# Dense inputs' part of the first top layer: per tile into the accumulation, or once for all tiles and added by VectorE

### Which function is being tuned?

```python
e = jnp.stack([tbl_0[ids[:, 0]], ..., tbl_25[ids[:, 25]]], axis=1)     # 512 x 26 x 32
x1 = jnp.einsum('bik,bjk,hij->bhk', e, e, W1) + b1[None, :, None]
x2 = jnp.einsum('bik,bjk,hij->bhk', x1, e, W2) + b2[None, :, None]
z = jnp.sum(jnp.concatenate([x1, x2], axis=1), axis=-1)                # 512 x 256
h = jnp.concatenate([z, dense_ctx], axis=1)                            # dense_ctx: 512 x 16
h = jnp.maximum(h @ W_top1 + b_top1, 0.0)                              # 272 x 512
h = jnp.maximum(h @ W_top2 + b_top2, 0.0)                              # 512 x 256
y = h @ W_top3
```

### Which lines change?

The dense inputs are loaded four times side by side, each copy followed by columns of ones, and turned by four transposes into 128 rows: four quadrants of 32 rows that hold the same 17 rows of use. The weights' 17 rows lie in the matching quadrant for each of the four output blocks. Four matmuls of 512 columns, one from each quadrant into a PSUM bank of its own, give the dense part of all tiles; ScalarE stores it in `dense_h`. This stands in the prologue, behind `pick_rows(3)`. In each tile VectorE adds it to the PSUM result and writes `h1_sb`, on which ScalarE then applies the relu in place.

```diff
-        dense_sb = sb("dense_sb", [P, TILES, DENSE])
-        denseT = sb("denseT", [32, TILES, P])
+        dense_sb = stack[:, :, :, :].rearrange("p l c r -> p (l c r)")[:, 0:TILES * P].rearrange(
+            "p (t m d) -> p t m d", t=TILES, m=MID1)
+        denseT = sb("denseT", [P, TILES, P])
+        dense_h = sb("dense_h", [P, MID1, TILES, P])
...
-        dense_ps = ring[1]
+        dense_ps = ring[0]
...
-                sp.dma_start(dense_sb[:, :, :], dense_ctx.rearrange("(t p) f -> p t f", p=P)).then_inc(s_dense, 16)
-                sp.dma_start(wt1d[0:DENSE, :], w_top1[2 * P:2 * P + DENSE, :]).then_inc(s_top, 16)
-                sp.dma_start(wt1d[DENSE:DENSE + 1, :], b_top1.rearrange("(a n) -> a n", a=1)).then_inc(s_top, 16)
+                sp.wait_ge(s_ones, 1)
+                for m in range(1, MID1):
+                    sp.dma_start(dense_sb[:, :, m, 0:DENSE],
+                                 dense_ctx.rearrange("(t p) f -> p t f", p=P)).then_inc(s_dense, 16)
+                sp.dma_start(dense_sb[:, :, 0, 0:DENSE], dense_ctx.rearrange("(t p) f -> p t f", p=P)).then_inc(s_dense, 16)
+                for m in range(MID1):
+                    sp.dma_start(wt1d[m * K:m * K + DENSE, :],
+                                 w_top1[2 * P:2 * P + DENSE, m * P:(m + 1) * P]).then_inc(s_top, 16)
+                    sp.dma_start(wt1d[m * K + DENSE:m * K + DENSE + 1, :],
+                                 b_top1[m * P:(m + 1) * P].rearrange("(a n) -> a n", a=1)).then_inc(s_top, 16)
...
+            def relu1(t):
+                for g in range(HALVES if t == LAST else 1):
+                    ms = slice(g * M_HALF, (g + 1) * M_HALF if t == LAST else MID1)
+                    act.wait_ge(s_pre, t + g + 1)
+                    nc.scalar.activation(h1_sb[:, ms, :], h1_sb[:, ms, :],
+                                         ACT.Relu).then_inc(s_h1, 1 if t == LAST else HALVES)
...
+            act.wait_ge(s_dense_pe, 1)
+            nc.scalar.copy(denseT[:, :, :].rearrange("d t (b q) -> d t q b", q=QUADS),
+                           dense_ps[:, :].rearrange("d (t q b) -> d t q b", t=TILES, q=QUADS)).then_inc(s_denseT, 1)
             copy_turned(0, 1)
...
             copy_picked(3)
+            act.wait_ge(s_dense_h_pe, 1)
+            for m in range(MID1):
+                nc.scalar.copy(dense_h[:, m].rearrange("p t b -> p (t b)"), ring[m][:, :]).then_inc(s_dense_h, 1)
...
+            nc.vector.memset(dense_sb[:, :, :], 1.0).then_inc(s_ones, 1)
             ones_of(0)
...
-            nc.vector.memset(denseT[:, :, :], 1.0)
...
+            def add_dense(t):
+                for g in range(HALVES if t == LAST else 1):
+                    ms = range(g * M_HALF, (g + 1) * M_HALF if t == LAST else MID1)
+                    dve.wait_ge(s_h1_pe, MID1 * t + ms[-1] + 1)
+                    if t >= 1:
+                        dve.wait_ge(s_h2_pe, MID2 * t)
+                    if g == 0:
+                        dve.wait_ge(s_dense_h, MID1)
+                    nc.vector.tensor_tensor(h1_sb[:, ms[0]:ms[-1] + 1, :],
+                                            h_ps[g][:, 0:len(ms) * P].rearrange("p (m b) -> p m b", b=P),
+                                            dense_h[:, ms[0]:ms[-1] + 1, t, :], ALU.add).then_inc(s_pre, 1)
...
             for t in range(1, TILES):
                 features_of(t)
+                add_dense(t - 1)
+            add_dense(LAST)
...
+            def dense_turned():
+                pe.wait_ge(s_dense, 16 * MID1)
+                pe.wait_ge(s_own, len(own_banks) - 1)
+                for u in range(TILES):
+                    last = nc.tensor.transpose(dense_ps[:, u * P:(u + 1) * P],
+                                               dense_sb[:, u].rearrange("p m d -> p (m d)"), ident[:, :])
+                last.then_inc(s_dense_pe, 1)
+            def dense_products():
+                pe.wait_ge(s_top, TOP_DMAS)
+                turned(pe, EARLY)
+                for m in range(MID1):
+                    rows = slice(m * K, m * K + DENSE + 1)
+                    last = nc.tensor.matmul(ring[m][:, :], wt1d[rows, :], denseT[rows, :, :].rearrange("d t b -> d (t b)"),
+                                            start=True, stop=True)
+                last.then_inc(s_dense_h_pe, 1)
...
-                for m in range(MID1):
-                    nc.tensor.matmul(h1_at(t, m), wt1d[0:DENSE + 1, m * P:(m + 1) * P], denseT[0:DENSE + 1, t, :],
-                                     start=(m in firsts), stop=False, skip_group_check=True)
...
+            dense_turned()
             group_rows(0)
...
             pick_rows(3)
+            dense_products()
```

More of the change, by code:

```diff
@@ L124, in dlrm_cin_tower @@
         bias_z = sb("bias_z", [P, 2])
-        dense_sb = sb("dense_sb", [P, TILES, DENSE])
-        denseT = sb("denseT", [32, TILES, P])
+        dense_sb = stack[:, :, :, :].rearrange("p l c r -> p (l c r)")[:, 0:TILES * P].rearrange(
+            "p (t m d) -> p t m d", t=TILES, m=MID1)
+        denseT = sb("denseT", [P, TILES, P])
+        dense_h = sb("dense_h", [P, MID1, TILES, P])
         wt1 = sb("wt1", [P, 2, TOP1])
-        wt1d = sb("wt1d", [DENSE + 1, TOP1])
+        wt1d = sb("wt1d", [P, P])
         wt2 = sb("wt2", [P, MID1, TOP2])
@@ L193, in dlrm_cin_tower @@
         s_denseT = sem("s_denseT")
+        s_ones = sem("s_ones")
+        s_dense_h_pe = sem("s_dense_h_pe")
+        s_dense_h = sem("s_dense_h")
+        s_pre = sem("s_pre")
         s_fieldsT = sem("s_fieldsT")
@@ L287, in dlrm_cin_tower @@
         assert len(turn_ps) == len(turn_banks)
-        dense_ps = ring[1]
+        dense_ps = ring[0]
+        TOP_DMAS = 16 * (2 * MID1 + 4)
         def turned(eng, upto):
@@ L434, in _ @@
                     copy_turned(LATE, len(turn_banks))
[L435 to L441, removed]
                     act.wait_ge(s_w1s, 1)
-                    act.wait_ge(s_top, 96)
+                    act.wait_ge(s_top, TOP_DMAS)
                 if t >= 1:
@@ L449, in _ @@
                     if t >= 1 and n == 0:
-                        relu1(t - 1, range(HALVES))
+                        relu1(t - 1)
                     if t >= 1 and n == 2:
@@ L462, in _ @@
             copy_z(LAST, 1)
-            relu1(LAST, range(HALVES))
+            relu1(LAST)
             relu2(LAST, range(MID2))
@@ L791, in turn @@
                         pe.wait_ge(s_other, OTHER_HALF)
+                        pe.wait_ge(s_denseT, 1)
                     if n == EARLY:
@@ L808, in moments @@
                         turned(pe, EARLY)
-                    if t == 1 and n == 0:
-                        pe.wait_ge(s_denseT, 1)
+                    if t == 0 and n < SLOTS:
+                        pe.wait_ge(s_dense_h, 2 * (n + 1))
                     if c == 0:
@@ L862, in contract @@
                     turn(LATE, len(turn_banks))
[L863 to L866, removed]
                 pe.wait_ge(s_lin, LINS * (t + 1))
@@ L871, in contract @@
                 add(1, s_terms + [(bsumT[:, :], mom_l[:, XG - 1, :])], False, True).then_inc(s_z_pe, 1)
+            def dense_turned():
[13 more added lines that the diff above has]
+                last.then_inc(s_dense_h_pe, 1)
             def hidden1(t):
-                if t == 0:
-                    pe.wait_ge(s_top, 96)
-                    pe.wait_ge(s_denseT, 1)
                 if t >= 1:
@@ L889, in hidden1 @@
                         last = nc.tensor.matmul(h1_at(t, m), wt1[:, k, m * P:(m + 1) * P], z_sb[:, k, :],
-                                                start=False, stop=(k == 1), skip_group_check=True)
+                                                start=(k == 0 and m in firsts), stop=(k == 1),
+                                                skip_group_check=True)
                         if k == 1:
```

### What did one profiled run look like?

One profiled execution on the slowest core, in us unless ns is written; L12 is line 12 of the kernel. 1 busy time (PEld: TensorE's weight loads), 2 busy tenths in 40 slices (PEclk: granted clock), 3 DMA queues, 4 the chain that ended last, 5 costly groups with the idle time before them and its releaser, 6 DMA issues.

```text
span 161.4 us, 3358 instructions
## 1 busy us (share of the span) xinstructions
PE 153.0 (95%) x1324; PEld 143.0 (89%) x1324; DVE 89.0 (55%) x276; ACT 72.4 (45%) x162; POOL 93.1 (58%) x95
## 2 busy tenths in 40 slices
PE   6779999899999999699999999999999999999994
PEld 5669986359999999589999999999999999999992
DVE  5994378997988999992069069002934920000000
ACT  3557522333368927023579003357900345790022
POOL 4778777787878777787777778777772000000000
PEclk9999999999999999999999999999999999999999
DMA  5969311001001111000111100110110000000000
GB/s 115 393 118 266 87 14 14 10 8 19 11 12 16 14 14 16 12 12 12 17 12 12 16 12 12 15 14 12 12 16 8 0 4 0 0 4 0 0 0 1
DMA packets 6362, 5.38 MB, mean 33 GB/s; under 512 B 3398, under 2 KB 5818, under 8 KB 6220
## 3 DMA queue, kind: packets, MB, share of 16 engines
q1 hardware_dynamic: 3532, 3.74, 7.8%
q0 software_dynamic: 2816, 1.45, 7.0%
HBM read 5.18 MB, written 0.00 MB: 32 GB/s over the span
## 4 chain that ended last, share of the span: by engine, by line
PE 73%; DVE 21%; issue 2%; DMA 1%; ACT 0%; DVEq 0%
PE ring_ps L820 29%; PE z_ps L847 19%; PE h_ps L889 5%; DVE stack L687 5%; DVE coef L660 4%; PE h_ps L901 3%; DVE mom L508 3%; PE ring_ps L733 3%; PE h_ps L884 3%; DVE feat L604 3%; PE z_ps L764 2%; PE h_ps L749 2%; DVE diag L590 2%; DVE feat L565 2%; PE ring_ps L798 1%
## 5 line engine op out<-in xcount | busy, mean ns | idle before, releaser
L329 POOL DMA_INDIRECT rows_sb<-in_tbl_dram,ids_sb x88 | 92.3, 1048 | 28.1 <-issue 26.5
L820 PE MATMUL ring_ps<-diag,feat 128*109 128x108 f32 x512 | 51.6, 260 | 1.7 <-DVE diag L590 1.7
L820 PEld LDWEIGHTS ring_ps<-diag,feat 128*109 128x109 f32 x512 | 50.4, 176 | 2.5 <-issue 2.5
L604 DVE TENSOR_TENSOR feat<-feat 128x728 f32<-128x728 f32 x32 | 28.3, 911 | 0.4
L346 ACT COPY mom<-ring_ps 109x448 f32<-109x448 f32 x32 | 17.0, 532 | 22.4 <-PE ring_ps L820 22.2
L847 PE MATMUL z_ps<-mom,coef_x 91*128 91x128 f32 x208 | 23.9, 276 | 0.0
L565 DVE STREAM_TRANSPOSE feat<-rows_sb 128x416 f32<-128x416 f32 (+2 forms) x12 | 7.3, 643 | 29.8 <-DMA rows_sb<-in_tbl_dram,ids_sb 29.7
L847 PEld LDWEIGHTS z_ps<-mom,coef_x 91*128 91x128 f32 x208 | 23.5, 192 | 0.0
L590 DVE TENSOR_TENSOR diag<-feat,mask 128x416 f32<-128x416 f32 x32 | 17.8, 587 | 0.1
L347 ACT COPY mom<-ring_ps 64x416 f32<-64x416 f32 x32 | 15.9, 498 | 0.2
L369 ACT ACTIVATE z_sb<-z_ps,bias_z 128x128 f32<-128x128 f32 x8 | 2.9, 367 | 25.5 <-PE z_ps L847 25.4
(11 more groups left out here) (104 smaller groups left out, 146.4 us busy)
## 6 DMA issues: line engine op xcount, KB each, us to landing
feat<-in_L_rec_W_dram SPq DMA_DIRECT2D x1, 1664.0 KB, 6.9
rows_sb<-in_tbl_dram,ids_sb POOLq DMA_INDIRECT x88, 2.4
wt<-in_W_top_dram SPq DMA_DIRECT2D x2, 512.0 KB
diag<-in_tbl_dram SPq DMA_DIRECT2D x4, 125.0 KB
w_sb<-in_L_rec_W_dram SPq DMA_DIRECT2D x1, 338.0 KB
ids_sb<-in_ids_dram SPq DMA_DIRECT2D x1, 52.0 KB, 2.2
bias_in<-in_L_rec_b_dram SPq DMA_DIRECT2D x2, 0.5 KB
dense_sb<-in_dense_ctx_dram SPq DMA_DIRECT2D x1, 32.0 KB, 10.0
```

The lines of the kernel that those rows point to most:

```text
L329: nc.gpsimd.indirect_dma_start(rows_sb[:, t, f * K:(f + 1) * K], None, tables[f], bass.IndirectOffsetOnAxis(ap=ids_sb[:, t, f:f + 1], axis ...
L604: nc.vector.tensor_tensor(dst, one.unsqueeze(2).to_broadcast([P, CHUNK, ND, C]), two, ALU.mult).then_inc(s_pairs[c], 1)
L820: last = nc.tensor.matmul(into[0:ROWS, b, 0:COLS * QUADS], feat[:, t % 2, c, s, 0:ROWS], diag[:, t % 2, s].rearrange("p l q -> p (l q)"), ...
```

### How long did it take before?

| | |
|---|---|
| time, median of 3 (range) | 163.49 us (163.29 to 163.79) |
| the profiled execution's own time | 163.24 us |
| its span in the profile | 161.4 us |
| granted TensorE clock | 1.00 throughout |
| busy: TensorE | 153.0 us, 95% of the span |
| busy: VectorE | 89.0 us, 55% |
| busy: ScalarE | 72.4 us, 45% |
| busy: GpSimd (gathers) | 93.1 us, 58% |
| chain that ended last | PE 73%, DVE 21%, issue 2%, DMA 1% |

### What was expected?

TensorE was taken to set the pace, never idle from 69 us until the tail. From 163.5 us, 4.3 and 0.5 saved and 0.3, 1.2, 0.7 and 0.5 added gave 161.4, rounded up to 161.6 us; range 160.4 to 164.0.

### Did it help?

Change in run time: -1.1%.

| | before | after |
|---|---|---|
| time, median of 4 (range) | 163.64 us (163.29 to 164.24) | 161.81 us (161.51 to 162.47) |
| the profiled execution's own time | 163.24 us | 161.51 us |
| its span | 161.4 us | 159.1 us |
| granted TensorE clock in it | 1.00 | 1.00 |
| busy: TensorE, VectorE, ScalarE | 153.0, 89.0, 72.4 us | 149.3, 92.0, 74.3 us |

The ratio is 0.989, 95% interval 0.985 to 0.993: 1.8 us less. The span is 2.3 us shorter; what lies outside the span grew from 1.8 to 2.4 us.

The account below looks back on a forecast made before the run.

Parts of the forecast that it names:

- Four tiles times 1.08 us removed, 4.3 us: TensorE's chain: each tile's dense products stand in it with 1.08 us; removing them saves 4.3 us, all on the path.
- The memset of the transposed dense inputs gone from VectorE's chain, 0.5 us: Memset of denseT (0.48 us) leaves the chain, its larger successor falls into idle VectorE time: 0.5 us saved.
- A short wait of 0.3 us and 1.2 us for the products: Prologue, at 37 us: 0.3 us waiting for the last coefficient copy, then four overlapping 512-column products, 1.2 us, added.
- A stall of 0.7 us in tile 2's network, since VectorE's features end at 130.0 us: Tile 2: gathers hold the features until 130.0 us while TensorE comes 2.5 us earlier, so about 0.7 us of stall.
- Half an addition and its handover in the tail, 0.5 us: Tail half: one VectorE addition and its handover are exposed, adding 0.5 us.
- The top layer's weights might come late (165.5 us): Prologue: extra copies' issue pushes weights past 40 us, TensorE stands 4 us from 37 us: 165.5 us; slower overall 0.15.
- Adding the terms up: Whole kernel: savings and costs summed on one path, 163.5 - 4.3 - 0.5 + 0.3 + 1.2 + 0.7 + 0.5 = 161.4 us.

### Why was the prediction nearly right?

It forecast 161.6 us and 161.81 us were measured. The main cause of the gain is that the dense products left TensorE's chain in every tile, and the cap on the gain is the gathers of embedding rows, which GpSimd issues one behind another and which set when the last tile's moments (the first TensorE work of that tile) can start. With nothing but the removal, the kernel before took 161.34 us; with the removal and three gathers fewer it took 158.14 us, against 163.31 us before. So the removal is worth 5.2 us, of which the gathers let through 2.0 (3.0 in the one execution of the removal alone at full clock).

- *Four tiles times 1.08 us removed, 4.3 us.* Too small. Each `hidden1` took 3.06 us before (1.08 of 17 rows, 1.98 of 128 rows) and 1.80 us after: 1.26 us each, 5.0 us in four, and the run with fewer gathers showed 5.2. The 128-row products alone became 0.18 us faster, and did so too when the 17-row products were taken out with nothing put in their place (1.80 us). Before, the weight loads had idle time ahead of them at the 17-row products and at the 128-row products behind them (0.4 and 0.5 us in all), after none. Why isn't shown. The Trainium skill's page TensorEngine Tiling says in Key Properties that a change of tiling mode drains TensorE; the 0.18 us would fit that, but no run here shows that the 17-row products ran in another mode.
- *The memset of the transposed dense inputs gone from VectorE's chain, 0.5 us.* Right: VectorE's comparisons behind it started at 5.03 us in place of 5.57, and at TensorE's first `pick_rows`, at 29.5 us, 0.42 us were left.
- *A short wait of 0.3 us and 1.2 us for the products.* Right: 0.46 and 1.14 us, a step of 1.61 us. The quadrants do overlap: with all four products in one quadrant the block took 5.83 us in the profiled execution, of it 4.48 us at half clock, which is 3.6 us of full clock; eight other passes of 512 columns took 3.60 us. That kernel took 165.97 us. The Trainium skill's page TensorE: Matmul & The Clock Gate gives 3.07 times for four row quadrants of 512 columns, in its section Why this matters for your kernels. The trace agrees: 3.6 over 1.14 is 3.2.
- *A stall of 0.7 us in tile 2's network, since VectorE's features end at 130.0 us.* The size was right, the place wrong, and with it the mechanism. The addition ended at 130.29 us, the relu at 131.01, and TensorE's `hidden2` took 0.08 us more than in the tiles before. (The 2.5 us by which TensorE was to come earlier were 2.2 by the prediction's own terms: three removals of 1.08 us and the memset's 0.5, less 1.5 for the prologue.) The stall of 0.65 us stood ahead of tile 3's moments: TensorE came at 124.03 us, and VectorE could begin the first `diag`, 0.6 us of work, only at 123.99 us, because the last gathered rows had landed at 123.06. The prediction looked at the end of VectorE's work and not at the first piece that TensorE waits for. With three gathers fewer the changed kernel took 160.41 us: the wait was gone and the span 0.9 us shorter.
- *Half an addition and its handover in the tail, 0.5 us.* Right: TensorE stood 0.61 us before the last `hidden2` where it had stood 0.12 us, and of the last removal 0.78 us were left.
- *The top layer's weights might come late (165.5 us).* They didn't. Three of the four copies of the dense inputs took 5.58 us to issue and the fourth 1.40, but of the weight quadrants only the first took 1.32 us and the others 0.31 each; the queue was done at 20.5 us and the weights were needed at 37 us. Even by the prediction's own prices (three copies of 2.12 us and six of 1.76 us, behind a queue that was done at 14.4 us before) the issue would have ended near 31 us, not past 40.
- *Adding the terms up.* This is the step that held by luck. Whatever TensorE gains or loses before 124 us is set against a wait. The prediction named the gathers for one term only, and took the 1.5 us of the prologue and the first two removals at face value. The prologue took back half of what the two removals gave, so that TensorE came to tile 3 only 1.26 us earlier, where before it had some 0.4 us of slack, and the wait took just 0.65 us (and 0.22 us more in the first group, 1.75 us in place of 1.53). Terms that were off also offset each other: the removal was 0.7 us larger than forecast, while the wait cost 0.2 us more than its 0.7 and the time outside the span grew by 0.6 us, which the prediction did not have. Had the prologue been free, most of its 1.6 us would have gone into the wait. The run that left its products out took 162.04 us, but there half clock ate the gain first. What shows it is what the change adds (prologue and additions together): 0.7 us of span with the gathers as they are (159.2 us against 158.5 with the removal alone) and 1.8 us with three gathers fewer (158.1 against 156.3), each from executions at full clock, of which the removal alone had one.

The chains end 2.35 us apart (the spans 161.4 and 159.1 us), and the median times 1.8. What lies outside the span was 1.8 us in all three profiled kernels without the quadrants and 2.0 to 2.4 us in those with them; no experiment was made on it, and it stays open.

### What carries over to other kernels?

When one engine is 95% busy, an edit that frees it is worth what the next wall lets through: before adding terms up, read when the first piece that this engine needs next becomes ready, not when its producer ends, and note how much slack that leaves (here under a microsecond in 163). An addition moved to another engine is free in the middle, behind work that doesn't need it, and shows in full at the tail. A test that takes the suspected wall away, run with and without the edit, shows more than either alone: 2.0 against 5.2 us here. Look at the clock in every such run, too: in two of the six here a stretch at half clock cost 1.6 us and hid the answer.

### What did the runs show of the hardware?

- Four float32 products of 17 rows by 512 columns, each from its own quadrant of 32 rows into its own PSUM bank, took 1.14 us together; eight passes of 512 columns and 125 rows in series took 3.60 us.
- The granted clock fell to 0.50 (1.2 GHz) 1.4 us into the 17-row products in one row group, in the profiled execution of that kernel. TensorE had been busy throughout them, behind a wait of 0.46 us. It came back at 49.7 us, after 5.8 us of 128-row products. With the same four products spread over the quadrants, behind the same wait, it stayed at 1.00 in the profiled execution.
- After an idle stretch of 1.96 and 1.93 us ahead of tile 1 the clock fell to 0.50 in the profiled execution of both kernels without the prologue's products, at a cost of 1.6 us each; after idle stretches of 2.17 us (the changed kernel, tile 1) and 2.30 us (the removal alone, tile 3) it stayed at 1.00. In the prologue it fell, between 8.4 and 9.1 us, in the three profiled executions in which TensorE had just stood 1.80 to 2.21 us, and stayed at 1.00 in those in which it had stood 1.11 to 1.25 us. Which of these happens the rows don't tell.
